# Attention of 1,024 tokens: the value matmuls one group later and behind the fourth score, the causal mask of the scores by extra contraction rows and a select on GpSimd

**Trace summary.** How to read it: one execution, slowest core, us unless ns; L and a number is a source line. 1 busy time by engine, 2 the same in 40 slices (tenths; PEclk the granted TensorE clock), 3 DMA queues, 4 the chain that set the end, 5 groups by cost and what they waited for, 6 DMA issues and landing times.

```text
span 778.7 us, 12573 instructions
## 1 busy us (share of the span) xinstructions
PE 748.2 (96%) x4792; PEld 539.2 (69%) x4792; DVE 447.8 (58%) x617; ACT 357.3 (46%) x701; POOL 40.7 (5%) x73
## 2 busy tenths in 40 slices
PE   4999999999999987999999999998899999999998
PEld 3788887888888754555655555554488788888886
DVE  4734366544777568877677777760177543453443
ACT  3433224434166600566677676677624333333331
POOL 4100010000212120000000000000021000000000
PEclk9999999999999995899999999999999999999999
DMA  8222622222015572450441514001002223223241
GB/s 306 85 81 90 274 82 82 94 108 81 1 54 203 196 188 35 87 93 9 87 72 24 94 27 68 5 5 43 1 2 81 82 85 117 82 85 118 81 135 54
DMA packets 23870, 67.99 MB, mean 87 GB/s; under 512 B 3060, under 2 KB 12148, under 8 KB 23364
## 3 DMA queue, kind: packets, MB, share of 16 engines
q1 hardware_dynamic: 23824, 67.36, 29.9%
HBM read 56.60 MB, written 12.06 MB: 88 GB/s over the span
## 4 chain that ended last, share of the span: by engine, by line
PE 91%; DVE 4%; ACT 3%; DMA 1%; issue 1%; SPq 0%; ACTq 0%; DVEq 0%
PE ring_ps L546 13%; PE ring_ps L548 13%; PE ring_ps L547 12%; PE bank L736 9%; PE bank L721 9%; PE bank L546 7%; PE bank L547 7%; PE bank L548 7%; PE ring_ps L674 6%; PE bank L725 3%; DVE maxp L1125 3%; PE ring_ps L681 2%; ACT probs L914 1%; PE ring_ps L696 1%; PE bank L652 1%; DMA raw<-w_ffn 1%
## 5 line engine op out<-in xcount | busy, mean ns | idle before, releaser
L914 ACT ACTIVATE probs<-bank 128x512 f32<-128x512 f32 (+3 forms) x366 | 160.3, 496 | 114.9 <-PE bank L725 90.8
L1125 DVE TENSOR_REDUCE maxp<-ring_ps 128x2 f32<-128x1024 f32 (+4 forms) x153 | 171.1, 1158 | 53.8 <-PE ring_ps L681 28.0
L546 PE MATMUL ring_ps<-xnT_hi,gu_hi 128*128 128x512 f32 x352 | 140.0, 398 | 3.0 <-DVE xnT_lo L963 2.7
L548 PE MATMUL ring_ps<-xnT_hi,gu_lo 128*128 128x512 f32 x352 | 139.5, 396 | 0.0
L547 PE MATMUL ring_ps<-xnT_lo,gu_hi 128*128 128x512 f32 x352 | 139.3, 396 | 0.0
L721 PE MATMUL bank<-rows 54*128 54x512 f32 (+3 forms) x366 | 125.4, 412 | 1.6 <-ACT probs L914 1.4
L674 PE MATMUL ring_ps<-rows 52*128 52x512 f32 (+3 forms) x384 | 109.2, 451 | 7.4 <-DVE maxp L1125 7.3
L721 PEld LDWEIGHTS bank<-rows 54*128 54x128 f32 x366 | 60.5, 188 | 65.4 <-ACT probs L914 62.1
L1004 DVE TENSOR_TENSOR hid<-ring_ps,silu 128x512 f32<-128x512 f32 x44 | 30.4, 691 | 100.5 <-PE ring_ps L548 95.0
L839 ACT ACTIVATE hid_hi<-hid 128x512 fp32r<-128x512 f32 x44 | 27.8, 632 | 129.1 <-DVE hid L1004 129.1
L736 PE MATMUL bank<-probs,v_aug 128*32 128x512 f32 (+3 forms) x768 | 82.1, 499 | 3.4 <-ACT oT L898 2.1
(11 more groups left out here) (92 smaller groups left out, 872.7 us busy)
## 6 DMA issues: line engine op xcount, KB each, us to landing
raw<-w_ffn SPq DMA_DIRECT2D x44, 768.0 KB, 4.4
qk_scr<-parts SPq DMA_DIRECT2D x4, 2048.0 KB, 7.1
rows<-qk_scr SPq DMA_DIRECT2D x28, 256.0 KB
rows<-qk_scr SPq DMA_DIRECT2D x36, 128.0 KB
raw_qkv<-w_qkv SPq DMA_DIRECT2D x1, 3072.0 KB, 11.3
x_tok<-x SPq DMA_DIRECT2D x8, 256.0 KB, 5.6
y<-x_tok SPq DMA_DIRECT2D x8, 256.0 KB, 3.6
xn<-w_out SPq DMA_DIRECT2D x1, 1024.0 KB, 4.7
```

Of the source, the lines that this page charges most:

```text
L546: pe.matmul(dst, a_hi, b_hi, start=start, stop=False)
L548: return pe.matmul(dst, a_lo, b_hi, start=False, stop=stop)
L914: act.activation(probs[:, u % 3, h, 0:width], bank_b(s, u, h)[0][:, 0:width], ACT.Exp).then_inc(probs_done, 1)
L1125: dve.reduce_max(dst, src, AX_X).then_inc(ring_a_used, 1)
```

**Old kernel.**

- median of 3 runs: 781.49 us (779.1 to 784.31)
- profiled execution: 780.53 us, span 778.7 us
- TensorE matmul busy: 748.2 us (96%), mean granted clock 0.982
- VectorE busy: 447.8 us (58%)
- ScalarE busy: 357.3 us (46%)
- GpSimd busy: 40.7 us (5%)

**Task.**

```python
def _layer_norm(x, w, b): ...            # mean, variance, eps 1e-5, times w plus b
def attn(x):                              # x: (1, 1024, 512)
    q, k, v = split(clip(einsum('bsd,ed->bse', x, w_qkv), -8, 8), 3)
    q, k = _layer_norm(q, q_ln_w, q_ln_b), _layer_norm(k, k_ln_w, k_ln_b)
    # 32 heads of 16
    scores = einsum('bqhd,bkhd->bhqk', q, k) * 16 ** -0.5
    rel = pos[None, :] - pos[:, None]     # key position minus query position
    scores = where(rel <= 0, scores + slopes[:, None, None] * rel, -inf)
    return einsum('bsd,ed->bse', softmax(scores) @ v, w_out)
def ffn(x):                               # 512 -> 1376 -> 512
    return (silu(x @ W_gate.T) * (x @ W_up.T)) @ W_down.T
x = x + 0.5 * ffn(layernorm(x))
x = x + attn(layernorm(x))
x = x + 0.5 * ffn(layernorm(x))
```

**Modification.** The value matmuls of a group are issued two groups later (`BEHIND = 2`), after the fourth score of that later group. The two bf16 mask matmuls of each diagonal score are gone. In their place the first 128 columns of a diagonal score are a matmul of their own over 61 contraction rows: 7 added rows mask in steps of 16 positions. The other columns are a second matmul over 54 rows. What is left unmasked inside a step of 16 is set to 0 after the exponential by `affine_select` on GpSimd, two instructions for each diagonal group, and the value matmuls wait for these. The added rows are loaded once into each of the four row buffers, by 8 DMAs each, and the first fill of each buffer is awaited with them. The floor of the maxima is set by a memset on GpSimd and no longer by a DMA. The two places where ScalarE reads the output accumulator, and those where it is transposed, move along. The max units keep their mask matmuls. Declarations of two semaphores are left out of the diff.

```diff
--- before.py
+++ after.py
@@ -53,6 +53,11 @@
 N_BIAS = 2 * PARTS
 ROW_MAX = ROW_BIAS + N_BIAS
 N_ROWS = ROW_MAX + PARTS
+
+
+STEP = 16
+N_STEPS = P // STEP - 1
+ROWS_DIAG = N_ROWS + N_STEPS
 RG = P // 2
 VC = HD + 1
 VW = 32
@@ -94,9 +99,12 @@
 KEY_GROUPS = [(b, kt, max(b * HALF, kt * P), kt // HT == b) for b in range(2) for kt in range((b + 1) * HT)]
 NG = len(KEY_GROUPS)
 HALF_END = (HT - 1, NG - 1)
+DIAGONAL = [g for g in range(NG) if KEY_GROUPS[g][3]]
 
 
 LAG = 6
+
+BEHIND = 2
 
 
 def groups_of(s):
@@ -148,7 +156,7 @@
     return uses
 
 
-OUT_PLACE = {1: LAG + 2, 0: (LAG + HT + 2) % NG}
+OUT_PLACE = {1: LAG + 1 + BEHIND, 0: (LAG + HT + 1 + BEHIND) % NG}
 MAX_PLACE = 1
 EARLY = len(EARLY_UNITS)
 EARLY_FROM = 4
@@ -164,7 +172,7 @@
     return sum(n_uses(r) for r in range(-1, s))
 
 
-def macaron_block(nc, x_in, w_ffn, w_qkv, w_out, ln_w, ln_b, ident_in, steps_in, mask_in, floor_in,
+def macaron_block(nc, x_in, w_ffn, w_qkv, w_out, ln_w, ln_b, ident_in, steps_in, mask_in, stairs_in,
                   bias_q, bias_k, out):
     ctx = ExitStack()
     with ctx:
@@ -265,6 +273,7 @@
         max_scr = nc.dram_tensor("max_scr", (2, PARTS, 2, 2, NT, P), F32, kind="Internal").ap()
         bias_scr = [nc.dram_tensor(f"bias_scr{i}", (NQ, 2, n, 2, S), F32, kind="Internal").ap()
                     for i, n in enumerate((N_BIAS, N_BIAS + PARTS))]
+        stair_scr = nc.dram_tensor("stair_scr", (2, N_STEPS, S), F32, kind="Internal").ap()
 
 
         ident_loaded = sem("ident_loaded")
@@ -384,8 +395,9 @@
                             return use_base(s) + k
             raise ValueError(use)
 
-        constants = ((steps, steps_in), (mask, mask_in), (maxp, floor_in), (lnw, ln_w), (lnb, ln_b))
+        constants = ((steps, steps_in), (mask, mask_in), (lnw, ln_w), (lnb, ln_b))
         V_LEAD = len(v_ps)
+        n_stairs_dma = 8
         n_rows_dma = 2 * (len(Q_RUNS) + len(K_RUNS) + 2)
         for kind in range(-1, NQ):
             assert kind == NQ - 1 or n_uses(kind) % 2 == 0
@@ -435,6 +447,7 @@
             for dst, src in zip(bias_scr, (bias_q, bias_k)):
                 sp.dma_start(dst.rearrange("g a r j t -> (g a r j) t"),
                              src.rearrange("g a r j t -> (g a r j) t")).then_inc(bias_moved, 16)
+            sp.dma_start(stair_scr, stairs_in).then_inc(bias_moved, 16)
             load_ffn(0)
             load_first(1)
             sp.wait_ge(ln_turned, HT * 4)
@@ -457,13 +470,21 @@
                                      bias_scr[c][g, a][:, :, tok]).then_inc(landed, 16)
 
 
+            def load_stairs(slot):
+
+                for c in range(2):
+                    for a in range(2):
+                        for j in range(2):
+                            sp.dma_start(rows[slot][a * RG + N_ROWS:a * RG + ROWS_DIAG, c, j, :].bitcast(F32),
+                                         stair_scr[c]).then_inc(rows_in[slot], 16)
+
             for j in range(NT // 2):
                 if j >= 2:
                     sp.wait_ge(parts_out[j % 2], 16)
                 if j == 2:
                     sp.wait_ge(parts_out[1], 16)
                     sp.wait_ge(qk_done, 2 * NT)
-                    sp.wait_ge(bias_moved, 2 * 16)
+                    sp.wait_ge(bias_moved, 3 * 16)
                     load_rows(0, slice(0, HALF), rows_early)
                 sp.wait_ge(part1_done, 2 * j + 2)
                 sp.dma_start(qk_scr.rearrange("n c p r t -> r (n c p) t")[:, :, j * 2 * P:(j + 1) * 2 * P],
@@ -484,7 +505,9 @@
                                  ).then_inc(max_in[g % SLOTS], 16)
 
             load_rows(0, slice(HALF, S))
+            load_stairs(0)
             load_rows(1)
+            load_stairs(1)
             sp.wait_ge(v_clipped, NT)
             for s in range(NQ):
                 move_max(s)
@@ -492,6 +515,8 @@
                     if s + 2 >= SLOTS:
                         sp.wait_ge(pv_done, NG * (s + 3 - SLOTS))
                     load_rows(s + 2)
+                    if s + 2 < SLOTS:
+                        load_stairs(s + 2)
 
             load_ffn(1)
             for t in range(NT):
@@ -525,6 +550,7 @@
             for a in (lnw, lnb):
                 pool.tensor_scalar(a[:, 0, :], a[:, 0, :], SCALE, None, ALU.mult).then_inc(q_scaled, 1)
             pool.memset(v_aug[:, :, :], 1.0).then_inc(v_ones, 1)
+            pool.memset(maxp[:, :, :, :, :], MASKED).then_inc(maxp_floor, 1)
             for l in range(1, 4):
                 ln(l)
             for t in range(NT):
@@ -535,6 +561,18 @@
                 pool.wait_ge(parts_out[j], 16 * NT // 4)
             pool.tensor_tensor(wout_lo[:, :, :], xn[:, :, :], wout_hi[:, :, :].bitcast(F32),
                                ALU.subtract).then_inc(wout_lo_done, 1)
+
+            def mask_probs(s, u):
+
+                for i in range(2):
+                    pool.wait_ge(probs_done, (s * NG + u) * QH + 2 * (i + 1))
+                    block = probs[:, u % 3, 2 * i:2 * i + 2, 0:P]
+                    pool.affine_select(block, block, [[0, 2], [1, P]], ALU.is_ge, 0.0, base=0,
+                                       channel_multiplier=-1).then_inc(probs_masked, 1)
+
+            for s in range(NQ):
+                for u in DIAGONAL:
+                    mask_probs(s, u)
             for l in range(4, 6):
                 ln(l)
@@ -717,18 +755,22 @@
                 else:
 
                     atleast(pe, probs_done, s * (NG * QH) + (QH * u + h + 1 - ago))
-                own, j = slice(h % 2 * RG, h % 2 * RG + N_ROWS), h // 2
-                ins = pe.matmul(ps[:, 0:width], rows[slot][own, 1, j, kt * P:(kt + 1) * P],
-                                rows[slot][own, 0, j, q0:q0 + width], start=True, stop=not diag)
-                for k in range(2 if diag else 0):
-                    own = slice(h % 2 * RG, (h % 2 + 1) * RG)
-                    ins = pe.matmul(ps[:, 0:P], mask[own, k, :], steps[own, k, :], start=False, stop=k == 1)
+                j = h // 2
+                for first, last, n in ((0, P, ROWS_DIAG), (P, width, N_ROWS)) if diag else ((0, width, N_ROWS),):
+                    own = slice(h % 2 * RG, h % 2 * RG + n)
+                    if first < last:
+                        ins = pe.matmul(ps[:, first:last], rows[slot][own, 1, j, kt * P:(kt + 1) * P],
+                                        rows[slot][own, 0, j, q0 + first:q0 + last], start=True, stop=True)
                 ins.then_inc(ring_b_done, 1)
 
             def values(s, u):
 
                 b, kt, q0, diag = KEY_GROUPS[u % NG]
-                pe.wait_ge(probs_done, s * (NG * QH) + QH * (u + 1))
+                if diag:
+                    turn = len(DIAGONAL) * (s + u // NG) + DIAGONAL.index(u % NG)
+                    pe.wait_ge(probs_masked, 2 * turn + 2)
+                else:
+                    pe.wait_ge(probs_done, s * (NG * QH) + QH * (u + 1))
                 if kt == 0:
                     atleast(pe, oT_done, s * 2 + (b + 2 * (u // NG)))
                 for h in range(QH):
@@ -762,26 +804,24 @@
             def step(s):
 
                 if s < NQ - 1:
-                    pe.wait_ge(rows_in[(s + 1) % SLOTS], 16 * n_rows_dma * ((s + 1) // SLOTS + 1))
+                    pe.wait_ge(rows_in[(s + 1) % SLOTS], 16 * (n_rows_dma * ((s + 1) // SLOTS + 1) + n_stairs_dma))
                 k = 0
                 for p, place in enumerate(steps_of(s)):
                     u = p - LAG
-                    active = s >= 0 and u in groups_of(s)
-
-                    behind = s > 0 and (active or u == 0) or active and u > 0
+                    group = s * NG + u
                     for h in range(QH):
                         for use in place[h]:
                             if s >= 0 or k >= EARLY:
                                 ring_a_use(s, k, use, (s + 1) % SLOTS)
                             k += 1
-                        if h == QH - 1 and behind:
-                            if s == 0 and u == 1:
-                                pe.wait_ge(v_clipped, NT)
-                            values(s, u - 1)
-                        if active:
+                        if 0 <= group < NQ * NG:
                             if u == 0 and h == 0:
                                 pe.wait_ge(max_in[s % SLOTS], 32 * (s // SLOTS + 1))
                             scores(s, u, h, (s if u >= 0 else s - 1) % SLOTS)
+                    if 0 <= group - BEHIND < NQ * NG:
+                        if group == BEHIND:
+                            pe.wait_ge(v_clipped, NT)
+                        values(s, u - BEHIND)
                     if s == NQ and u in (-2, -1):
                         attn_turn(u + 2)
                     if s == NQ and u == 1:
@@ -913,10 +953,10 @@
                         act.wait_ge(ring_b_done, s * (NG * QH) + (QH * u + h + 1))
                         act.activation(probs[:, u % 3, h, 0:width], bank_b(s, u, h)[0][:, 0:width],
                                        ACT.Exp).then_inc(probs_done, 1)
```

(22 more changed lines are left out.)

**Estimate beforehand.** TensorE was taken to bound the kernel, so time added to its matmul stream counts. From 781.5 us, 16 and 3 were subtracted, 3 and 1 added: 766.5 us, stated as 767, range 753 to 781.

**Outcome.** Change in run time: +4.0%.

The changed kernel takes 816.03 us in the median (807.8 to 826.45) against 782.42 us: slower, ratio 1.0399, 95% interval 1.031 to 1.0488. The profiled execution took 816.42 us, span 814.7 us.

What follows compares the result with a forecast made beforehand.

Steps and rivals of the forecast that it cites:

- the new mask: Diagonal scores: removing 256 mask matmul pairs gains 31 us, adding 192 splits costs 15 us; net gain 16 us.
- more DMAs: Ahead of the first step, where TensorE already idles 6.6 of 40 us: 16 more DMAs cost 1 us.
- The failed step: Score 3, without values ahead to cover the ring's wait for exponentials: binds in the last step, 3 us lost.
- counter-case: Wide score 3 waits some 0.3 us, losing about 20 us; splits eat masks' gain; ends at 790 us; slower: 0.11.
- The selects: On GpSimd, after the exponentials of diagonal groups: they have a whole group of slack and cost nothing.
- Scores 2 and 3 side by side: Values behind score 3 let both scores run together on their row groups: only 3 us gained, as these alternated before.

**Why the prediction was wrong.**

The prediction was 767 us, made of 16 us gained by the new mask, 3 us gained and 3 us lost by the new place of the values, and 1 us for more DMAs. Measured were 816 us. (A step is the work on four heads, 12 groups of four scores each, numbered 0 to 3; its length is taken from one transpose of the row maxima to the next. The kernel has eight.)

**The main cause.** The values were put behind score 3, the fourth of a group, which reuses the PSUM bank of score 0 and has to wait for its exponential. Ahead of it they had covered this wait. This alone makes a step at full clock about 2.85 us longer: 34.06 us against 31.20 us with only the values put back ahead of the fourth score, and 35.35 us against 32.52 us where the old masks were kept. That is some 20 us in all, by the number of score groups that share three banks (84 of 96, 12 a step). With the new order alone and the old masks the kernel took 809.7 to 837.7 us, as much as the whole change or more.

The prediction saw this wait, but took 3 us for it. It set four exponentials (2.4 us) against the work of a whole group, and let the wait bind in the last step only, where no matmuls for the maxima help to fill a group. What counts is the distance between two instructions. In one wide diagonal group of the changed kernel (460 to 463 us of its trace) the weights of score 3 could have been loaded 0.34 us after the end of score 0 (461.52 against 461.18 us), and the exponential takes 0.61 us; so the weight load waits there for 0.35 us. Over a stretch of several steps at full clock the exponentials make up 12.2% of the chain of work that ended last, against 0.8% before. In the last step the kernel gives the scores five banks in place of three, and behind the last transpose, where the last step lies, the changed kernel took 256.8 us and the kernel before 256.6. The failed step is this term: 3 us in the last step, set off against 3 us of gain, in place of some 20 us in all the others. The prediction's counter-case named the right mechanism, a wait of 0.3 us in every wide score 3 (0.35 us in the group measured), and gave it about 20 us, but only as the unlikely way. It counted 40 wide groups where the kernel has 48, which changes its sum by about 1 us.

**The clock, which the sum left out.** All times were taken at the granted clock of before. The changed kernel stood at half clock for 69 to 124 us of its runs, the kernel before for 34 us in the mean. In the profiled runs some 18 of the 35 us lost in the steps lie in the first three, beyond what their instructions cost at full clock. In both the clock fell to half near 290 us, where TensorE had almost stood still (0.68 and 0.33 of 2.5 us busy); before, it stood there for 27 us, in the changed kernel for 58 us, and for 27 us more from 363 us on. A step of one and the same kernel took 30.50 us at full clock and 37.65 us with 17.1 us of it at half.

So with the values put back ahead of the fourth score the kernel did not become fast again: it took 797.8 to 821.9 us, 1.029 times the time of before, as its clock stood at half for 83 to 151 us.

By the Trainium skill ("TensorE: Matmul & The Clock Gate", Part 1), a hardware monitor sets the clock by how busy the engine has recently been. The runs agree in part: in the mean over its runs, every kernel that gave TensorE less work in the same time stood at half clock for longer. The new mask alone, 40 matmuls fewer a step (331 to 291), raised the time at half clock from 34 to 85 us in the mean, the values two groups behind alone raised it to 55, both together to 136 (84 to 178 in four runs). They do not show what exactly is counted: TensorE was busy for 29.43 of 30.50 us in the last of these and lost the clock all the same. With the values past the fourth score the new mask made no difference that stands out of the spread (90 and 95 us in the mean). Why the clock falls where it does stays open.

**The mask.** Direction right, size too large: 1.32 us a step with the values two groups behind, some 10.6 us, in place of 16. With the values one group behind, as before the change, it is 0.80 us a step; there the selects stand on the chain with some 0.6 us. Even that gain is given back by the clock: the new mask alone took 1.0153 times the time of before.

**The selects.** That they have a whole group of slack and cost nothing was right for the changed kernel: without them a step at full clock takes 34.06 us, as with them.

**What was not seen.** The copies of the output accumulator were moved to after the second exponential, where ScalarE waits for value matmuls issued only just before. That costs 0.68 us a step (34.06 us against 33.38 with the copies alone put back, 31.20 against 30.51 with the values put back too), some 5.5 us in all. The prediction did not mention them. The lag of two itself costs 0.29 us a step with the old masks (31.84 against 31.55 us) and saves 0.24 us with the new one (30.51 against 30.75 us).

**Scores 2 and 3 side by side, and the DMAs.** The 3 us expected of the first can't be told from the runs; any such gain is inside the 2.85 us lost. The 1 us for the DMAs can't either: the first transpose came 0.5 us later (306.77 against 306.24 us).

**Sum at full clock.** -1.32 for the mask, +0.29 for the lag, +0.68 for the copy, +2.85 for the place make 2.50 us a step; measured are 34.06 less 31.55, 2.51 us. The parts add up in every combination with the lag of two to within 0.05 us. Against the prediction, the place (20), the clock (some 18), the mask (5), the copy (5) and the lag (2) make some 50 us, by this estimate, of the 49 us between 767 and 816.

**What to carry to other kernels.**

In a ring of buffers look at the distance from the instruction that frees a bank to the one that takes it, not at the sums of both engines over a period: work that stands between them hides the wait, and moving it out lays open what is left of it (0.35 us in one wide group here, 2.85 us in a step of 12 groups). Where an engine that is not the bottleneck runs its queue in order, a copy that waits for fresh results holds up everything behind it (0.68 us a step here). A kernel that TensorE bounds can get slower though each of its steps got shorter, if its granted clock falls, as with the new mask alone (step 30.75 us against 31.55, time 1.0153 of before): compare steps at full clock for the instructions, and the time at half clock by itself.

**What the runs showed of the hardware.**

The granted clock fell in the midst of attention while TensorE was busy nearly all the time. The first line below is of a step in which it did not fall, the others of the next step. Both are of the kernel with the new mask and the values two groups behind, ahead of the fourth score:

```profile
444.00:449.00 5.00, 4.53 (x56) 3.02 (x54) 4.97 (x5) 4.00 (x10) 1.63 (x4) 1.00 0.08 18
...
475.00:480.00 5.00, 4.71 (x58) 3.21 (x54) 4.76 (x5) 4.00 (x9) 1.62 (x4) 1.00 0.08 16
480.00:485.00 5.00, 4.80 (x26) 2.39 (x26) 1.97 (x2) 1.82 (x6) 1.22 (x3) 0.62 0.00 0
485.00:490.00 5.00, 5.00 (x32) 2.45 (x31) 2.64 (x4) 2.52 (x7) 0.81 (x2) 0.50 0.01 3
```

It fell from 2.4 to 1.2 GHz after a stretch with 4.71 of 5 us busy, and stayed there for 17.1 us, though TensorE showed no idle time from 482.5 us on. In the step before, a stretch with 4.53 of 5 us busy passed without a fall. With the new mask alone the clock fell after a stretch with 3.0 of 5 us busy, and stayed down for 51 us. What a us at half clock costs in time, fitted over the runs of one kernel, lies between 0.25 and 0.49 us.
